# Language-model tower with a routed feed-forward: the next round's embedding and transposes moved one group earlier in the attention loop, and one query matmul set between the last two groups' products

## What was changed

Four places move. On VectorE `embed_rows(n + 1)` goes from group 4 to group 3, so it stands ahead of the copy of group 4's transposes and of the row maximum of group 7; `normalise` goes from group 5 to group 4. On TensorE `embed_transposed(n + 1)` goes from after the products of group 6 to after those of group 5, and the first of the four query chunks from after the products of group 7 to between those of groups 6 and 7. On ScalarE the copy of the embedding's transposes stands ahead of the last group's copy. No instruction is added or removed.

```diff
@@ ScalarE
+                embed_transposed(n + 1)
                 transposed_probs(n, G - 1)
-                embed_transposed(n + 1)
@@ VectorE
                     if g == 3:
                         route_ranks(n)
-                    if g == 4:
+                    if g == 3:
                         dve.wait_ge(h_ready, n + 1)
                         embed_rows(n + 1)
+                    if g == 4:
+                        normalise(xn1, h_next, n * 2 + 2, xn1_ready)
                     if g == 5:
-                        normalise(xn1, h_next, n * 2 + 2, xn1_ready)
                         route_lists(n)
@@ TensorE
+                    if g == 5:
+                        embed_transposed(n + 1)
                     if g == 6:
-                        embed_transposed(n + 1)
+                        queries(n + 1, (0,))
                 last.then_inc(attn_psum, 1)
-                queries(n + 1, (0, 1))
+                queries(n + 1, (1,))
                 pe.wait_ge(attn_ready, n + 1)
```

## The computation

```python
h = W.at[token_indices].add(delta)[x]                    # x: (16, 128) ids, rows of 512
h = h + attn(layernorm(h), w_q, w_k, w_v, w_o)           # 32 heads of 16, 8 key/value heads, 128 positions
h = h + moe(layernorm(h), gate_weight, w_gate, w_up, w_down)   # 64 experts, top 8, 512 -> 192 -> 512

def attn(x, ...):
    q, k, v = x @ w_q.T, x @ w_k.T, x @ w_v.T            # split in heads, k and v repeated 4 times
    p = softmax(q @ k.T / sqrt(16))
    return (p @ v) @ w_o.T
```

## Where the time went without the edit

| | before |
|---|---|
| median of three runs | 655.71 us (650.53 to 657.73) |
| profiled execution, its own time | 649.13 us |
| its span | 647.4 us |
| TensorE (PE) busy | 572.6 us, 88% |
| VectorE (DVE) busy | 290.4 us, 45% |
| GpSimd (POOL) busy | 254.4 us, 39% |
| ScalarE (ACT) busy | 165.1 us, 26% |
| mean granted TensorE clock | 0.953 |

### Its profile

The page is one execution under the profiler, slowest core; times in us unless marked ns, Lnnn a source line. Parts: engine busy times, 40 slices in busy tenths (PEclk is TensorE's granted clock), DMA queues, the critical chain, the costliest instruction groups (busy, mean ns, idle before and its releaser), DMA issues.

```text
span 647.4 us, 10731 instructions
## 1 busy us (share of the span) xinstructions
PE 572.6 (88%) x2399; PEld 346.6 (54%) x2400; DVE 290.4 (45%) x878; ACT 165.1 (26%) x430; POOL 254.4 (39%) x232
## 2 busy tenths in 40 slices
PE   6889899999999805989999999999999999899677
PEld 6547586675757602545555455555555555455322
DVE  6877675867767572222333323332323333233222
ACT  2354452626345210111111111111111111111102
POOL 3102406052240664244444444445445544444400
PEclk9999998979799856999999999999999999999979
DMA  7699960001010003389989999999999999873356
GB/s 250 245 363 304 271 264 32 17 0 49 0 39 10 31 2 97 102 260 264 261 263 260 262 260 274 279 274 270 272 269 268 263 265 256 259 200 70 67 189 239
DMA packets 60955, 123.37 MB, mean 191 GB/s; under 512 B 14575, under 2 KB 18943, under 8 KB 60944
## 3 DMA queue, kind: packets, MB, share of 16 engines
q1 hardware_dynamic: 42256, 100.59, 49.2%
q0 software_dynamic: 17248, 20.03, 14.6%
q10 hardware_dynamic: 1440, 2.62, 1.1%
HBM read 102.08 MB, written 38.39 MB: 217 GB/s over the span
## 4 chain that ended last, share of the span: by engine, by line
PE 42%; DMA 21%; issue 17%; DVE 10%; POOL 3%; DVEq 3%; ACT 1%; SPq 1%; POOLq 0%; ACTq 0%
PE bank L1285 14%; DMA wo_nat<-xn_rows,gidx 13%; PE bank L1308 9%; DMA wq_nat<-xn_rows,gidx 4%; PE bank L1272 3%; PE bank L1130 3%; PE bank L1324 3%; DVEq L1016 2%; POOL expert_lists L499 2%; DVE ids_row_i L808 2%; DMA expert_lists<-list_rec,dest 2%; PE bank L1230 2%; PE bank L1301 2%; PE bank L1075 1%; DVE wkv_nat L1046 1%
## 5 line engine op out<-in xcount | busy, mean ns | idle before, releaser
L1285 PE MATMUL bank<-room,wo_nat 128*128 x520 | 179.0, 488 | 2.5 <-SPq L406 1.6
L1285 PEld LDWEIGHTS bank<-room,wo_nat 128*128 128x128 f32 x520 | 93.8, 190 | 54.4 <-issue 2.9
L1308 PE MATMUL bank<-room,picked 96*128 x256 | 120.5, 593 | 0.0
L1025 DVE SCALAR_TENSOR_TENSOR is_e<-bank,lists,attn 128x192 f32<-128x192 f32 x65 | 27.2, 418 | 158.6 <-ACT attn L667 158.6
L667 ACT ACTIVATE attn<-bank 128x192 f32<-128x192 f32 x65 | 21.5, 330 | 266.8 <-PE bank L1285 266.8
L542 POOL DMA_INDIRECT wo_nat<-xn_rows,gidx x34 | 35.5, 1044 | 90.1 <-DVE wkv_nat L1046 68.5
L499 POOL DMA_INDIRECT expert_lists<-list_rec,dest x48 | 57.6, 1199 | 33.9 <-DVE my_slot L859 21.7
L542 POOL DMA_INDIRECT wq_nat<-xn_rows,gidx x34 | 35.5, 1044 | 74.6 <-DVE ids_row_i L1046 49.0
L1308 PEld LDWEIGHTS bank<-room,picked 96*128 96x128 f32 x256 | 44.3, 193 | 30.7 <-issue 30.7
L661 ACT COPY wo_nat<-bank 128x512 f32<-128x512 f32 x66 | 38.6, 585 | 52.0 <-PE bank L1272 47.8
L629 ACT ACTIVATE wq_nat<-bank,negmax 128x128 f32<-128x128 f32 x160 | 45.1, 372 | 16.9 <-DVE negmax L903 16.9
(11 more groups left out here) (249 smaller groups left out, 754.1 us busy)
## 6 DMA issues: line engine op xcount, KB each, us to landing
room<-in_L_ffn_w_gate_dram SPq DMA_DIRECT2D x64, 384.0 KB, 4.5
room<-in_L_ffn_w_up_dram SPq DMA_DIRECT2D x64, 384.0 KB, 9.8
room<-in_L_ffn_w_down_dram SPq DMA_DIRECT2D x64, 384.0 KB, 18.4
xn_rows<-zeros SPq DMA_DIRECT2D x1, 4096.0 KB, 13.1
y_even_rows<-zeros SPq DMA_DIRECT2D x1, 4096.0 KB, 24.3
y_odd_rows<-zeros SPq DMA_DIRECT2D x1, 4096.0 KB, 29.3
out_dram<-wq_nat SPq DMA_DIRECT2D x16, 256.0 KB, 2.0
room<-y_even_rows SPq DMA_DIRECT2D x3, 512.0 KB, 5.8
```

The costliest lines, as they stand in the source:

```text
L1285: last = mm(bank[2 + u][:, 0:2 * I], xgT[u][:, c, :], wgu[:, bass.ds(slot, 1), :, c * I:(c + 1) * I].rearrange("p o w i -> p (o w) i"), st ...
L1308: last = mm(bank[6 + u % 2][:, :], hidT[u % 2][:, c, :], wdn[:, bass.ds(slot, 1), c * D:(c + 1) * D].rearrange("p o n -> p (o n)"), start= ...
```

## Measured

The edit cost 2.0% of the run time.

The change makes the kernel slower: 663.79 us (657.28 to 667.38) against 653.12 us (647.8 to 657.73) for the kernel before, a ratio of 1.0202 with a 95% interval of 1.0127 to 1.0276. The ratios and intervals in this document compare the faster executions of each kernel, so they are not the quotients of the medians. The profiled execution of the changed kernel took 667.38 us with a span of 665.6 us and a mean granted clock of 0.928; that of the kernel before took 649.13 us with 647.4 us and 0.953. The two profiles are 18.2 us apart, the medians 10.7 us, so the pair of profiles shows more than the typical loss: the profile after is a dear execution of the changed kernel, and the one before a cheap execution of its own.

A forecast was written before the change was run, and what follows sets the result against it. TensorE was taken to limit the three middle rounds and GpSimd to hold back two others: 3 x 1.2 less 2 x 0.5 gives +2.6 us, or about -4 if dips are spared. Taking the middle, it predicted 656.0 us, range 650.5 to 661.0.

The forecast's parts named there:

- The wait and the order of the path: Attention loop: VectorE's copy of group 4's transposes starts 1.8 to 1.9 us later, delaying TensorE, while routing starts earlier.
- TensorE would lose about 1.4 us ahead of group 4's products: Group 4's products on TensorE move from 166.42 to about 167.8, waiting for VectorE's copy that ends near 167.7.
- the attention transposes would come 1.3 us later: TensorE, round at the full clock: 1.4 us lost, 0.23 us won back, last products one query chunk later.
- the routing would start 0.8 us earlier: VectorE's list work moves from 170.06 to about 169.2, and GpSimd's scatters with it, by 0.8 us.
- the low clock as a fixed thing: Middle rounds, embedding's transposes to projection: clock 0.58, 7.7 us against 4.8 us at 1.00; priced as if the dip stays.
- the three rounds with a dip: Three middle rounds, where TensorE itself is the limit: each loses about 1.2 us if the same dip stays.
- the first and the fifth win 0.5 us each: Two rounds where GpSimd holds the normalised row back, 2.57 us in the fifth: earlier routing is worth about 0.5 us.
- new idle time at most spare some dips: Attention loop: if shifted idle time spares some dips, about 1 us per round is won, sum about -4.
- The prediction's strongest way to a faster end: Clock stays at 1.00 in all rounds; GpSimd's earlier scatters set the round, 0.9 us less each; about 651 us.
- the middle of the two sums, +2.6 and -4 us: Whole kernel: +2.6 us if the dips stay, about -4 if some are spared; the middle was taken, giving 656.0 us.
- The gain in a round at the full clock: Attention loop: about 0.5 us where GpSimd holds the row back, 0.9 us per round if the clock stays 1.00.

## Review

### Why the prediction was wrong

**The main cause.** The change slows the kernel because VectorE's sum and moments of the next embedding now stand ahead of its copy of group 4's transposes. TensorE waits 1.1 us for that copy, among short matmuls, and in many rounds its clock then falls to half for 7 to 14 us. Four measurements show it. With that reordering alone in the kernel before, the time was 664.38 us, as with the whole change (663.79 us). With the copy put ahead of the sum again in the changed kernel it was 653.73 us, level with the kernel before. With the wait left in and filled by two matmuls that nothing reads it was 649.26 us, and the profiled loop had no time at half the clock, against 55.25 us in the changed kernel's profile. With only the split of the query chunks undone it stayed at 666.49 us. The executions without a profile agree: the granted clock over the whole span was 0.917 to 0.943 in the 13 executions of the three kernels with the unfilled wait, 0.935 to 0.958 in 32 of the kernel before, and 0.953 to 0.968 in the ten with the wait filled.

**The wait and the order of the path: right.** The prediction held that TensorE would lose about 1.4 us ahead of group 4's products; it waits 1.11 us. It held that the attention transposes would come 1.3 us later in a round at the full clock; counted from the logits' maximum they came at 23.8 us (110.12 less 86.31) against 22.5 us before (211.26 less 188.72). It held that the routing would start 0.8 us earlier; it starts 1.1 us earlier.

**The step that failed: the low clock as a fixed thing.** The prediction of 656.0 us took the low stretches of the rounds before as they were, priced the three rounds with a dip (such a stretch) at 1.2 us more each, let the first and the fifth win 0.5 us each, and let new idle time at most spare some dips. For a dip of the old length its price was about right: with the unfilled wait, rounds with a dip of 7.0 us took 38.9 us (one with the query pair whole, one with the embedding's sum alone moved), against 37.7 to 37.9 us before. But the runs showed that the idle time lengthens the dips, to 10.5 us in most rounds of these two runs and to 13.75 us in the changed kernel's profile. There a round with a dip took 42.1 us, 4.3 us more than the 37.8 us before, over three times the 1.2 us that was allowed. The first round, put down as a gain of 0.5 us, ended 11.0 us later, with two dips in it, and the fifth took 4.3 us more. The prediction's strongest way to a faster end was that the earlier query chunk and the new idle time would keep the clock at 1.00. It was work in that idle time that did so, and the time then was 649.26 us; that this is not far from the 651 us named for that way is luck. A slip beside it: the middle of the two sums, +2.6 and -4 us, is -0.7 us, which from 655.71 us gives 655.0 and not 656.0 us; it does not explain the miss.

**The gain in a round at the full clock: not shown by the round's length.** The prediction had 0.5 to 1.0 us per round. Rounds at the full clock took 36.1 us, 1.7 us less than the 37.8 us of the rounds before, but those each hold a dip of 3.5 to 7 us. At equal clocks the difference is small: with the wait removed, a round with a dip of 7.0 us took 38.3 us, no less than before. The kernel before and the kernel with the filled wait both ran their first round at 1.00, and from VectorE's first copy of transposes to the logits' maximum it took 31.47 us (43.84 to 75.31) and 31.24 us (43.82 to 75.06). A gain is left once the query chunks are also put back together: rounds at the full clock then took 35.1 us, and the kernel 648.03 us, 0.9858 of the kernel before (0.9786 to 0.993).

**The clock's two levels.** In the low stretches of the loop the granted clock was 0.50 to 0.54 as read with their edges, between them 1.00. The Trainium skill, "TensorE: Matmul & The Clock Gate", Part 1: The HAM clock gate, says that the slow clock is the default and that activity releases it, with two levels of 1.2 and 2.4 GHz. The trace agrees on the two levels; on activity it agrees in part, as filling the wait kept the upper level, while TensorE was listed as busy through a whole 13.75 us at the lower. In the third and fifth rounds of the changed kernel's profile the clock fell within 1.7 us of the end of the 1.11 us wait, with no long idle time near it; in the second and fourth rounds the same wait was not followed by a fall. The Trainium skill, "TensorE: Matmul & The Clock Gate", section A second HAM failure mode, tells of a kernel whose TensorE stands briefly idle between groups of matmuls often enough that its clock swings between the levels. The trace agrees in the two rounds where the clock fell.

**What stays open.** In the profile after, the first low stretch begins at 41.5 us, 17 us ahead of the first instruction that the change moved (58.37 us), and the kernel with the embedding's sum alone moved has one at the same place; the profiled kernel before has none there. By the round lengths, where 13.75 us at half the clock cost 6 us (42.1 against 36.1), it is worth an estimated 6 of the first round's 11.0 us. It is part of why the profiles are 18.2 us apart and the medians 10.7 us, and nothing here shows what decides it from one execution to the next. Nor do the runs show why the same wait is followed by a fall in some rounds and not in others, or whether the added matmuls would help as much elsewhere in the round. Behind the loop the rest of the span took 416.9 to 431.9 us in the eight profiles, so the time of a single profile says little about the loop. It was also not settled why moving the query chunk alone left 45.5 us at half the clock in its one profile and no loss in its median (0.9927, interval 0.9827 to 1.0027).

### What to carry to other kernels

When an instruction is moved up on an engine that is not the bottleneck, look at what then stands behind it, and whether TensorE waits for that: in this loop of short matmuls a wait of about 1 us cost some 6 us in a round whose clock fell for 13.75 us. Read the granted clock by stretch in both traces before explaining a loss by the path, and compare rounds at an equal clock before putting a gain down to the order. Test a suspected wait by filling it with matmuls that nothing reads: that leaves the data path late and takes away only the idle time. Where the wait can be removed by order, as by putting the copy first, that comes before filling it.

### What the runs showed of the hardware

Added work made a kernel faster: two matmuls of 224 columns in each of five waits, some 0.9 us each time, took 14.5 us off the median of the changed kernel (663.79 to 649.26 us), with the clock at 1.00 through the profiled loop. The low stretches within rounds two to five lasted about 3.5, 7, 10.5 or 13.75 us, and with the unfilled wait the round's length went with them: 36.1 us with none, 38.9 us with 7.0, 40.4 to 40.6 us with about 10.5, and 42.1 us with 13.75. TensorE was busy through nearly all of a low stretch (13.75 of 13.75 us in the third round after), so being busy at the low clock did not at once bring it back. When the clock fell in the third round after, the engine had waited 1.11 us and then done the products of group 4 and one set of transposes.
